# GpSimd clears a scrap of 400 words per partition ahead of each quad of gathers in the two attention passes

### What does this kernel compute?

```python
# L2, d = 16 features per head, 8 heads
x_src = x[src].reshape(-1, h, d)
x_dst = x[dst].reshape(-1, h, d)
alpha = jnp.einsum('ehd,hd->eh', x_src, a_src) + jnp.einsum('ehd,hd->eh', x_dst, a_dst)
alpha = jnp.where(alpha >= 0, alpha, 0.2 * alpha)
seg_max = jnp.maximum(jax.ops.segment_max(alpha, dst, num_segments=n), 0.0)
alpha = jnp.exp(alpha - seg_max[dst])
alpha = alpha / jnp.maximum(jax.ops.segment_sum(alpha, dst, num_segments=n)[dst], 1e-10)
out = jax.ops.segment_sum(x_src * alpha[..., None], dst, num_segments=n)
# L3
scores = jnp.sum(Q[targets] * K[sources], axis=-1) * scale + (edge_features @ We + be)
exp_s = jnp.exp(scores - jax.ops.segment_max(scores, targets, num_segments=n_nodes)[targets])
probs = exp_s / (jax.ops.segment_sum(exp_s, targets, num_segments=n_nodes) + 1e-10)[targets]
aggregated = jax.ops.segment_sum(probs[:, :, None] * V[sources], targets, num_segments=n_nodes)
return aggregated @ Wo + bo
```

### What does the change do?

Ahead of the four indirect DMAs of each quad, in both attention passes, GpSimd now sets a buffer of 128 x 400 f32 words to zero, which nothing reads. Each memset first waits for the one before it.

```diff
+SCRAP = 400
...
+        scrap = sb("scrap", [P, SCRAP])
...
+        scrap_set = sem("scrap_set")
...
                 for q in range(NQ_FULL):
                     if q >= QUADS:
                         pool.wait_ge(agg, at_agg[f"{n}"] + QUAD * (q + 1) - SPAN)
+                    if n > 2 or q:
+                        pool.wait_ge(scrap_set, (n - 2) * NQ_FULL + q)
+                    nc.gpsimd.memset(scrap[:], 0.0).then_inc(scrap_set, 1)
                     for t in range(QUAD * q, QUAD * (q + 1)):
                         nc.gpsimd.indirect_dma_start(
                             ring[:, t % SPAN, :], None, table,
```

### What did one profiled run look like?

One profiled execution on the slowest core, in us unless ns is written; L12 is line 12 of the kernel. 1 busy time (PEld: TensorE's weight loads), 2 busy tenths in 40 slices (PEclk: granted clock), 3 DMA queues, 4 the chain that ended last, 5 costly groups with the idle time before them and its releaser, 6 DMA issues. The chain is left out here.

```text
span 4706.9 us, 57812 instructions
## 1 busy us (share of the span) xinstructions
PE 2907.0 (62%) x16167; PEld 2510.1 (53%) x16167; DVE 2124.8 (45%) x5291; ACT 1490.0 (32%) x3880; POOL 3238.2 (69%) x3309
## 2 busy tenths in 40 slices
PE   6765555536656444444444878888785667767667
PEld 5654444436643333333334766777664555555555
DVE  8853333324442001000002555555556677777777
ACT  3221111100004343333333444444443344444442
POOL 2557777777713777777775777777773777777774
PEclk7577777767877555555555677666777788888888
DMA  3553333337733221222223444444442555555553
GB/s 100 188 161 124 132 133 127 124 118 280 262 117 136 53 52 50 53 53 53 53 53 84 107 107 107 109 108 107 109 107 73 156 155 156 157 157 156 157 157 94
DMA packets 262095, 563.26 MB, mean 120 GB/s; under 512 B 70904, under 2 KB 83065, under 8 KB 260860
## 3 DMA queue, kind: packets, MB, share of 16 engines
q0 software_dynamic: 119856, 280.99, 21.9%
q1 hardware_dynamic: 131858, 265.37, 16.8%
q10 hardware_dynamic: 10090, 13.23, 1.0%
HBM read 410.82 MB, written 150.10 MB: 119 GB/s over the span
## 5 line engine op out<-in xcount | busy, mean ns | idle before, releaser
L714 POOL DMA_INDIRECT work<-rel_table,idx_b x808 | 770.9, 954 | 396.0 <-issue 245.9
L699 POOL DMA_INDIRECT msgs<-work,idx_a x808 | 815.3, 1009 | 289.9 <-issue 241.2
L730 POOL DMA_INDIRECT work<-gat_table,idx_a x808 | 777.5, 962 | 285.2 <-issue 274.2
L730 POOL DMA_INDIRECT work<-kv_table,idx_a x808 | 776.6, 961 | 284.7 <-issue 243.1
L1247 PE MATMUL banks<-work,arena 128*128 128x128 f32 x1616 | 414.8, 437 | 591.9 <-DMA work<-rel_table,idx_b 589.4
L797 ACT ACTIVATE arena<-iota,dst_local 128x128 f32<-128x128 f32 x1616 | 514.5, 389 | 645.2 <-PE banks L1016 639.5
L1247 PEld LDWEIGHTS banks<-work,arena 128*128 128x128 f32 x1616 | 356.6, 325 | 656.0 <-issue 656.0
L1029 PE MATMUL banks<-work,arena 128*128 128x136 f32 x3232 | 609.5, 348 | 30.3 <-ACT arena L804 24.5
L1029 PEld LDWEIGHTS banks<-work,arena 128*128 128x128 f32 x3232 | 565.5, 254 | 67.0 <-issue 50.8
L904 ACT ACTIVATE arena<-iota,dst_local 128x128 f32<-128x128 f32 x808 | 257.6, 389 | 553.6 <-PE banks L1247 553.6
L1375 DVE TENSOR_TENSOR acc<-acc,banks 128x544 f32 x404 | 287.9, 713 | 274.1 <-PE banks L1016 248.9
(11 more groups left out here) (320 smaller groups left out, 4650.6 us busy)
## 6 DMA issues: line engine op xcount, KB each, us to landing
work<-msgs SPq DMA_DIRECT2D x105, 516.0 KB, 6.2
attr<-turned_all SPq DMA_DIRECT2D x204, 256.0 KB
turned_all<-work SPq DMA_DIRECT2D x202, 256.0 KB, 3.5
w_rel<-turned_all SPq DMA_DIRECT2D x200, 256.0 KB, 2.8
msgs<-work,idx_a POOLq DMA_INDIRECT x808, 2.4
work<-rel_table,idx_b POOLq DMA_INDIRECT x808
work<-gat_table,idx_a POOLq DMA_INDIRECT x808
work<-kv_table,idx_a POOLq DMA_INDIRECT x808
```

What stands on the lines that cost most here:

```text
L699: nc.gpsimd.indirect_dma_start(msgs_all, bass.IndirectOffsetOnAxis(ap=idx_a[:, t:t + 1], axis=0), msg_ring[:, t % SPAN, :], None).then_inc ...
L714: nc.gpsimd.indirect_dma_start(row_ring[:, t % SPAN, :], None, rel_table, bass.IndirectOffsetOnAxis(ap=idx_b[:, t:t + 1], axis=0)).then_in ...
L730: nc.gpsimd.indirect_dma_start(ring[:, t % SPAN, :], None, table, bass.IndirectOffsetOnAxis(ap=idx_a[:, t:t + 1], axis=0)).then_inc(quad_i ...
```

### What were the times without the change?

| | us |
|---|---|
| median of 3 runs | 4720.93 |
| the profiled execution's own time | 4708.75 |
| span of the profiled execution | 4706.9 |
| PE busy | 2907.0 (62%) |
| VectorE busy | 2124.8 (45%) |
| ScalarE busy | 1490.0 (32%) |
| GpSimd busy | 3238.2 (69%) |
| PE busy in 1030 us of the first attention pass, of the second | 820.92, 709.72 |
| chain that ended last, GpSimd's share | 25%, all on line 730; "issue" 9% |

### Did it help?

Run time went up by 2.6%.

The changed kernel takes 4843.12 us (4836.96 to 4848.72, 8 runs) against 4718.04 us (4712.39 to 4722.77, 8 runs) for the kernel before, measured beside it: a ratio of 1.0265, 95% interval 1.0254 to 1.0276, or 125 us more.

A forecast was written before the change was run, and what follows sets the result against it. GpSimd's issuing of indirect transfers was taken to bound both attention passes; about 0.42 us more at each of 404 quads, about 170 us, on 4,721 us gave 4,890 us, range 4,800 to 4,965.

The forecast's parts named there:

- GpSimd paces both passes, with no slack: Both attention passes: GpSimd's issuing of indirect transfers sets the pace, 5.0 us a quad, so all added time reaches the end.
- a memset of 400 words takes 0.43 us: On GpSimd, ahead of each quad: 0.83 ns a word over a base of 0.095 us, so 0.43 us for 400 words.
- a quad's boundary, 0.30 us before, becomes 0.58 to 0.88 us: On GpSimd between quads: 0.28 to 0.58 us more each, 113 to 234 us over 404 quads, about 170 us taken.
- start 0.15 us after the transfer: At a quad's boundary on GpSimd: a memset may start only some 0.15 us after the transfer's end.
- its own full 0.30 us: At a quad's boundary on GpSimd: the transfer after the memset may or may not need its own 0.30 us gap.
- the gap alone might hide the memset: Rival, GpSimd's gaps: only the 0.30 us gap hides the memset, so 404 times 0.13 us still add 50 us; no separate chance.
- all of it runs beside and nothing is added: Rival, on GpSimd: memset runs beside descriptor work and gaps, issues stay 1.25 us apart, time stays 4,721 us; same: chance 0.05.
- the other engines have room: Both attention passes: the engines other than GpSimd have room for a quad every 5.4 us.
- TensorE's clock doesn't matter: Both attention passes: the granted TensorE clock shouldn't matter to the time; no size given.

### Why was the prediction right in direction and too high by 47 us?

**The main cause.** In the two attention passes GpSimd issues indirect transfers back to back, a group of four (a quad) after the other, and has no slack; the memset stands in its order between two of them. From the end of a quad's last transfer to the start of the next quad's first one it took 0.305 us on average before the change and 0.611 us after it: 0.450 us of memset and 0.165 us behind it (31.3 us over 190 such gaps in each pass) in place of the gap of 0.305 us. Over the 402 boundaries inside the passes the additional 0.306 us make 123 us. The passes grew by 122.2 us in the trace and the median by 125 us. With the same memsets on VectorE the kernel took 20 us more than before instead of 125, so about 105 us, 84%, went with the memset's place in GpSimd's order. With memsets of 8 words there it took 4 us more, within the uncertainty.

**That GpSimd paces both passes, with no slack: right.** It was read from the idle time of the issuing line, nearly all "issue" and only 13.7 us of waiting for ring slots in 2,045 us, and from VectorE's 263.8 us of waiting for gathered rows in the first pass. Memsets of 600 words instead of 400 confirmed it: 67 us more of memset gave 70 us more of time. The Trainium skill, "Perfetto Trace Analysis", section "What 'DMA-bound' means", describes a kernel bound by the issuing engine's sequencer, whose profiled window is descriptor generation and not data movement. The trace agrees in that an issue takes a median of 944 ns for rows of 136 words and 946 ns for rows of 256 words; it differs in that the issues are not solid, with 0.30 us between them.

**That a memset of 400 words takes 0.43 us: right, 5% low.** It was drawn from two memsets at the kernel's start, 0.52 us for 512 words and 0.20 us for 128. Measured 0.450 us. With 8, 100, 400 and 600 words the memset took 123, 198, 450 and 617 ns, so 0.84 ns a word above 100 words. The Trainium skill, "GPSIMD Engine Reference", section "3.1 Elementwise — side-by-side cycle accounting", puts a short loop body at 1.03 cycles an element, which at that page's clock of 1.2 GHz is an estimate of 0.86 ns a word; the rows agree within 3%. Whether the memset runs as such a loop no run here shows.

**That a quad's boundary, 0.30 us before, becomes 0.58 to 0.88 us: the term that was mis-sized.** The forecast took the middle, 0.73 us; the boundary came out at 0.61 us, near the lower end. Two guesses lay under it. The memset was taken to start 0.15 us after the transfer; it starts at once (0.00 us), and this is the part that failed. The transfer behind it was given anything from nothing to its own full 0.30 us; it needs 0.17 us, close to the middle of that guess, which no row supported: that was luck. So of the 0.30 us gap the memset covers 0.14 us. The forecast charged 0.42 us more a quad (the middle of its own limits, 0.28 and 0.58, is 0.43) where it was 0.31 us; 404 times 0.11 us are 44 of the 47 us by which the forecast was too high, and the other 3 us are the kernel before, forecast from 4,721 us and measured at 4,718 us beside the change.

The 0.15 us rested on a row that was misread. Two memsets at the kernel's start were taken to stand 0.15 us apart, but it is their starts that do: the first runs for 0.20 us from 0.97 us, the second starts at 1.12 us, before the first has ended. So these rows showed no gap ahead of a memset. Without the 0.15 us the same sum runs from 0.43 to 0.73 us, with 0.58 us in the middle, and the measured 0.61 us lies 0.03 us above that instead of 0.12 us below the 0.73 us.

**That the gap alone might hide the memset, so that 404 times 0.13 us add 50 us, or that all of it runs beside and nothing is added: neither happened at 400 words.** A memset is hidden only up to the 0.14 us that the gap can take. With 8 words (0.123 us) the time moved by 4 us, ratio 1.0008 with an interval that holds 1; with 100 words ahead of every one of the 1616 transfers (0.198 us each) it rose by 109 us, where 320 us of memset were added: two thirds of them ran in gaps that had been idle.

**That the other engines have room, and that TensorE's clock doesn't matter: right.** VectorE's waits for gathered rows rose from 263.8 to 359.5 us and from 104.3 to 168.4 us. TensorE's mean granted clock was 0.68 of full speed in the first pass before and after; in the second it was 0.84 before, with TensorE busy for 69% of the time, and 0.81 after, with 68%. The second pass grew only 5 us more than the first (63.7 against 58.5 us), and 4.6 us of that are the issues themselves, which took 2.2 us more in the second pass and 2.4 us less in the first than before.

### What carries over to other kernels?

In this kernel one engine issues work back to back and nothing but "issue" ends its idle time. There each instruction put into its order cost about its own length less what it covered of the gap it landed in: a short one was free and a long one was not. To price such a change, look for the gap in the timeline, take gaps from the end of one row to the start of the next and not from start to start, and give the part that is covered its own term. Splitting a long instruction over several gaps pays only if a piece covers more than it costs to be one: 400 words as four memsets of 100 took 320 instead of 182 us of GpSimd's time and still saved 16 us (109 us more than before instead of 125). Giving the work to VectorE, which waited for GpSimd, saved far more: 20 us more than before.

### What was not expected of the hardware?

The gap of 0.30 us between two indirect transfers on GpSimd is not all fixed. A memset between them starts 0.00 us after the first, and the second starts 0.16 to 0.19 us after the memset's end, with 8, 100, 400 and 600 words alike. So the cost of a memset was its length less about 0.14 us with 100 words and more, and none of the 0.12 us was left with 8 words.

In the kernel with 158 us of VectorE memsets beside the transfers, the 1616 issues took 11.5 us more in all than before, 7 ns each. Whether the memsets did that was not shown: with four memsets of 100 words a quad on GpSimd and none on VectorE, the issues took 9.3 us more.
